# Mean and mean of squares of a norm as two 64-column products in one PSUM bank

## What was changed

Both statistics go to one bank: the mean to partitions 0 to 63 (from the left 64 columns of the matrix), the mean of squares to partitions 64 to 127. Square, variance, logarithm and exponential work on 64 partitions; the exponential and the multiply are issued twice, to write both halves of `R` and `MR`. The fourth bank is no longer used by the norms, and `ss` no longer waits for the chain. The counters `l_rs` and `l_mr` go up by two for each norm, and `lap`, `hn` and `yap` wait for both halves. The diff, without the changed counts in `sc`, `hn` and `yap`:

```diff
@@ -360,6 +360,8 @@
         ps = self.st.enter_context(self.nc.psum_tensor("pR", [128, 3 * 512], F32))
         self.pS = self.st.enter_context(self.nc.psum_tensor("pS", [128, 2048], F32))
         self.pO = self.st.enter_context(self.nc.psum_tensor("pO", [128, 512], F32))
+
+        self.MEAN, self.MSQ = self.pS[0:64, 1024:1536], self.pS[64:128, 1024:1536]
         self.ring = [ps[:, 512 * k:512 * (k + 1)] for k in range(3)]
         self.pT = ps[:, 1024:1536].bitcast(BF16)
         self.XTv = self.XT[:].rearrange("p (j b n) -> p j b n", j=DJ, b=NB)
@@ -463,12 +465,14 @@
                         e.wait_ge(S["zn"], n_zn)
                         e.wait_ge(S["ss_ln"], n_ss)
                     if q:
-                        e.wait_ge(S["l_mr"], q)
+                        e.wait_ge(S["l_mr"], 2 * q)
                 e.wait_ge(S["l_sq"], 8 * q + j + 1)
                 sq = self.SQ["lq", kind, i, j]
-                e.matmul(self.sbank(2), self.ONEM[:], self.lsrc(kind, i, j),
+
+
+                e.matmul(self.MEAN, self.ONEM[:, 0:64], self.lsrc(kind, i, j),
                          start=(j == 0), stop=(j == DJ - 1))
-                e.matmul(self.sbank(3), self.ONEM[:], self.SQB[:, BT * sq:BT * (sq + 1)],
+                e.matmul(self.MSQ, self.ONEM[:, 64:128], self.SQB[:, BT * sq:BT * (sq + 1)],
                          start=(j == 0), stop=(j == DJ - 1)).then_inc(S["filled"], 1)
                 n_ln = q + 1
             elif k == "qk":
@@ -489,7 +493,7 @@
                     if n_sc:
                         e.wait_ge(S["p_exp"], 2 * n_sc)
                 if c == 2 and n_ln:
-                    e.wait_ge(S["l_mr"], n_ln)
+                    e.wait_ge(S["l_mr"], 2 * n_ln)
                 if c >= 3:
                     e.wait_ge(S["zn"], 8 * n + c - 2)
                 elif n:
@@ -502,9 +506,6 @@
             elif k == "ss":
                 _, n, c = p
                 e.wait_ge(S["z_sq"], 8 * n + c + 1)
-                if c == 0:
-                    if n_ln:
-                        e.wait_ge(S["l_mr"], n_ln)
                 if n_ss:
                     e.wait_ge(S["ss_ln"], n_ss)
                 q = self.SQ["qk", n, c]
...
@@ -706,17 +707,20 @@
                 q = self.LQ[kind, i]
                 e.wait_ge(S["filled"], F["lst", kind, i, DJ - 1])
                 if q:
-                    e.wait_ge(S["l_rs"], q)
-                e.activation(self.V1[:], self.sbank(2), AF.Square).then_inc(S["l_m2"], 1)
+                    e.wait_ge(S["l_rs"], 2 * q)
+
+                v = self.V1[64:128, :]
+                e.activation(v, self.MEAN, AF.Square).then_inc(S["l_m2"], 1)
                 e.wait_ge(S["l_var"], q + 1)
-                e.activation(self.V1[:], self.V1[:], AF.Ln).then_inc(S["l_ln"], 1)
+                e.activation(v, v, AF.Ln).then_inc(S["l_ln"], 1)
                 e.wait_ge(S["l_ln"], q + 1)
                 if self.HAP[kind, i]:
                     e.wait_ge(S["h_ap"], self.HAP[kind, i])
                 if self.LAP[kind, i]:
                     e.wait_ge(S["l_ap"], self.LAP[kind, i])
-                e.activation(self.RH if kind == "F" else self.R[:], self.V1[:], AF.Exp,
-                             scale=-0.5).then_inc(S["l_rs"], 1)
+                r = self.RH if kind == "F" else self.R[:]
+                for h in (0, 64):
+                    e.activation(r[h:h + 64, :], v, AF.Exp, scale=-0.5).then_inc(S["l_rs"], 1)
             elif k == "qk":
                 _, n, c = p
                 s = self.SQ[p]
@@ -830,18 +834,17 @@
                 _, kind, i = p
                 q = self.LQ[kind, i]
                 e.wait_ge(S["l_m2"], q + 1)
-                e.scalar_tensor_tensor(self.V1[:], self.sbank(3), 1e-5, self.V1[:],
+                v = self.V1[64:128, :]
+                e.scalar_tensor_tensor(v, self.MSQ, 1e-5, v,
                                        op0=OP.add, op1=OP.subtract).then_inc(S["l_var"], 1)
-                e.wait_ge(S["l_rs"], q + 1)
+                e.wait_ge(S["l_rs"], 2 * q + 1)
                 if self.HAP[kind, i]:
                     e.wait_ge(S["h_ap"], self.HAP[kind, i])
                 if self.LAP[kind, i]:
                     e.wait_ge(S["l_ap"], self.LAP[kind, i])
-                if kind == "F":
-                    e.tensor_tensor(self.MRH, self.sbank(2), self.RH,
-                                    op=OP.mult).then_inc(S["l_mr"], 1)
-                else:
-                    e.tensor_tensor(self.MR[:], self.sbank(2), self.R[:],
+                r, mr = (self.RH, self.MRH) if kind == "F" else (self.R[:], self.MR[:])
+                for h in (0, 64):
+                    e.tensor_tensor(mr[h:h + 64, :], self.MEAN, r[0:64, :],
                                     op=OP.mult).then_inc(S["l_mr"], 1)
             elif k == "lap":
                 _, b, jp = p
...
```

More of the change, by code:

```diff
@@ L851, in dve @@
                     e.wait_ge(S["l_ap"], a - 1)
+                e.wait_ge(S["l_rs"], 2 * self.LQ["A", b] + 2)
                 e.tensor_tensor(tmp, self.asum(b)[:].rearrange("p (j n) -> p j n", j=DJ)[:, 2 * jp:2 * jp + 2, :],
@@ L855, in dve @@
                 e.wait_ge(S["l_mul"], a)
-                e.wait_ge(S["l_mr"], self.LQ["A", b] + 1)
+                e.wait_ge(S["l_mr"], 2 * self.LQ["A", b] + 2)
                 e.tensor_tensor(self.xj(2 * jp, 2 * jp + 2, b), tmp,
@@ L875, in dve @@
                         e.wait_ge(S["filled"], F["w1", n - 1, NPC - 1, "t"])
-                    e.wait_ge(S["l_rs"], self.LQ["F", n] + 1)
+                    e.wait_ge(S["l_rs"], 2 * self.LQ["F", n] + 2)
                     e.wait_ge(S["x2"], 8 * n + 8)
@@ L882, in dve @@
                     e.wait_ge(S["h_mul"], a)
-                    e.wait_ge(S["l_mr"], self.LQ["F", n] + 1)
+                    e.wait_ge(S["l_mr"], 2 * self.LQ["F", n] + 2)
                     e.tensor_tensor(hj, hj, self.MRH, op=OP.subtract).then_inc(S["h_ap"], 1)
@@ L1029, in dve @@
                     e.wait_ge(S["l_ap"], a - 1)
+                    e.wait_ge(S["l_rs"], 2 * self.LQ["Y", b] + 2)
                     e.tensor_tensor(self.TMP[:, BT * (jj % 2):BT * (jj % 2 + 1)], self.x(jj, b),
@@ L1032, in dve @@
                 e.wait_ge(S["l_mul"], a)
-                e.wait_ge(S["l_mr"], self.LQ["Y", b] + 1)
+                e.wait_ge(S["l_mr"], 2 * self.LQ["Y", b] + 2)
                 if u:
```

## The program it belongs to

```python
def _layernorm(x, axis=-1, eps=1e-5):
    m = jnp.mean(x, axis=axis, keepdims=True)
    v = jnp.var(x, axis=axis, keepdims=True)
    return (x - m) / jnp.sqrt(v + eps)
...
    x = L0_attn_x                                     # (8, 2048, 1024)
    x = _layernorm(x + _L0_attn_ref(x, ...), axis=-1) # q * cumsum(k * v) * sigmoid(gate)
    x = _layernorm(x + _L0_ffn_ref(x, ...), axis=-1)
```

## The kernel as it stood

| | before |
|---|---|
| median of 3 runs (lowest to highest) | 1898.6 us (1897.03 to 1947.4) |
| the profiled execution's own time | 1896.93 us |
| its span on the slowest core | 1895.1 us |
| TensorE (PE) busy | 1695.5 us, 89% |
| VectorE (DVE) busy | 965.7 us, 51% |
| ScalarE (ACT) busy | 779.7 us, 41% |
| share of the chain that ended last: PE, DVE, ACT | 71%, 13%, 6% |

### Its profile

How to read it: one execution, slowest core, us unless ns; L and a number is a source line. 1 busy time by engine, 2 the same in 40 slices (tenths; PEclk the granted TensorE clock), 3 DMA queues, 4 the chain that set the end, 5 groups by cost and what they waited for, 6 DMA issues and landing times.

```text
span 1895.1 us, 31369 instructions; the slowest of 8 cores (1891.8 to 1895.1 us)
## 1 busy us (share of the span) xinstructions
PE 1695.5 (89%) x9872; PEld 788.1 (42%) x10064; DVE 965.7 (51%) x1803; ACT 779.7 (41%) x1431; POOL 173.1 (9%) x243
## 2 busy tenths in 40 slices
PE   6989778677998999899989998999889989999995
PEld 2434333243443444344434444444344434444442
DVE  1455564686346832683257227822682458343243
ACT  2445445465334623462345234523462346331211
POOL 3321111111000000000000000000000000000000
PEclk9999899899999999999999999999999999999998
DMA  9920000321663466467545753475346834679992
GB/s 160 167 46 23 11 23 1 79 46 24 110 116 59 82 123 113 85 109 133 101 85 107 128 92 80 90 132 95 80 90 112 141 73 82 115 142 169 159 162 66
DMA packets 40172, 180.57 MB, mean 95 GB/s; under 512 B 4176, under 2 KB 12624, under 8 KB 27344
## 3 DMA queue, kind: packets, MB, share of 16 engines
q0 software_dynamic: 28656, 157.30, 48.4%
q1 hardware_dynamic: 11360, 21.26, 3.5%
HBM read 323.25 MB, written 12.58 MB: 177 GB/s over the span
## 4 chain that ended last, share of the span: by engine, by line
PE 71%; DVE 13%; issue 7%; ACT 6%; DMA 1%; DVEq 1%; ACTq 0%; POOL 0%; POOLq 0%
PE pR L631 31%; PE pR L648 11%; PE pR L448 9%; PE pS L499 6%; ACT P L754 3%; DVE NM L931 3%; PE pR L530 3%; PE pR L617 3%; PE pR L582 2%; PE pS L469 2%; DVE P L945 2%; PE pS L471 1%; DVE PT L953 1%; DMA XT<-xT 1%; PE pO L604 1%
## 5 line engine op out<-in xcount | busy, mean ns | idle before, releaser
L631 PE MATMUL pR<-HN,WA 128*128 128x512 bf16 (+1 forms) x2701 | 612.9, 379 | 3.9 <-ACT GT L779 0.9
L631 PEld LDWEIGHTS pR<-HN,WA 128*128 128x128 bf16 (+1 forms) x2752 | 269.7, 99 | 323.9 <-issue 4.6
L648 PE MATMUL pR<-WA 128*128 128x512 bf16 (+1 forms) x1330 | 366.6, 384 | 9.9 <-issue 6.5
L995 DVE SCALAR_TENSOR_TENSOR WA<-pR,VEC,GT 128x512 bf16<-128x512 f32 (+1 forms) x176 | 132.0, 750 | 385.3 <-PE pR L631 353.7
L779 ACT ACTIVATE GT<-pR,VEC 128x512 bf16<-128x512 f32 (+1 forms) x176 | 120.9, 687 | 483.6 <-PE pR L631 478.5
L448 PE MATMUL pR<-XT,WA 128*128 128x512 bf16 x992 | 251.4, 402 | 24.8 <-DMA XT<-xT 17.3
L754 ACT ACTIVATE P<-pS,NM 128x640 bf16<-128x640 f32 (+4 forms) x256 | 184.0, 723 | 185.5 <-DVE NM L931 132.3
L648 PEld LDWEIGHTS pR<-WA 128*128 128x128 bf16 (+1 forms) x1408 | 121.3, 98 | 161.8 <-issue 47.9
L931 DVE TENSOR_REDUCE NM<-pS 128x1 f32<-128x640 f32 (+4 forms) x256 | 177.0, 733 | 16.6 <-PE pS L570 16.1
L448 PEld LDWEIGHTS pR<-XT,WA 128*128 128x128 bf16 x1024 | 98.6, 102 | 148.1 <-issue 50.9
L582 PE MATMUL pR<-EYE,P 128*128 128x128 bf16 x1120 | 104.6, 219 | 61.7 <-DVE PT L953 40.0
(11 more groups left out here) (87 smaller groups left out, 1569.5 us busy)
## 6 DMA issues: line engine op xcount, KB each, us to landing
WA<-w_i POOLq DMA_DIRECT2D x80, 1024.0 KB, 9.1
WA<-w_i POOLq DMA_DIRECT2D x64, 704.0 KB, 7.5
outT<-SB SPq DMA_DIRECT2D x32, 256.0 KB, 6.4
WA<-wa POOLq DMA_DIRECT2D x7, 1024.0 KB, 46.3
WQKV<-wqkv_i POOLq DMA_DIRECT2D x6, 1024.0 KB, 47.6
WA<-w_i POOLq DMA_DIRECT2D x8, 768.0 KB, 7.8
TAB<-rope SPq DMA_DIRECT2D x8, 512.0 KB, 4.5
x1h<-XT SPq DMA_DIRECT2D x4, 1024.0 KB, 5.0
```

Source lines behind the costliest of these rows:

```text
L631: ins = e.matmul(bank[0:wd, :], self.slot(i)[:, w0 + 128 * j:w0 + 128 * j + wd], self.HN[:, BT * j:BT * (j + 1)], start=(j == 0), stop=(j ...
L648: ins = e.matmul(self.ring[r], self.slot(i)[0:kk, 128 * pc:128 * (pc + 1)], self.hg(pc)[0:kk, :], start=(pc == 0), stop=(pc == NPC - 1))
L995: e.scalar_tensor_tensor(self.hg(c)[0:wd, :], self.ring[self.RB[p]][0:wd, :], self.vec(n // NB, O_B1A + c)[0:wd, :], self.GT[0:wd, g0:g0 + ...
```

## Timing with the edit

Change in run time: +1.0%.

| | before | after |
|---|---|---|
| runs with all cores undisturbed | 1897.0 to 1898.6 us | 1917.7 and 1918.2 us |
| ratio, with its 95% interval | | 1.0105 [1.0076, 1.0134] |
| span of the slowest core | 1895.1 us | 1916.7 us |
| TensorE busy, of the slowest core | 1695.5 us (9872 of 10064 products recorded) | 1721.4 us (all recorded) |
| TensorE busy, six cores with all products recorded | 1710.5 to 1715.2 us | 1714.2 to 1722.9 us |

The change made the kernel slower by 1.05%, some 20 us.

A forecast was written before the change was run, and what follows sets the result against it. TensorE, busy 89% of the span, was taken as the bound. Pairs lose about 2 us, four exposed norms add 3 us, the last 0.7 us: near +5 us; with some change-over perhaps hidden, 1901 us, range 1886 to 1913.

The forecast's parts named there:

- The 64-column products run side by side, but a pair pays the change-over alone: Statistics products on TensorE: 0.22 us plus 0.23 us for way in and back, 0.45 against 0.43 us; 128 pairs lose about 2 us.
- the 27 us of two products side by side: Statistics products on TensorE: 128 times 0.215 us, some 27 us, would go if pairs ran side by side at no other cost.
- The chain grows by a second multiply of 0.69 us; four exposed norms add 3 us, the last norm 0.7 us: Chain of each norm: second multiply of 0.69 us, second exponential beside it; four exposed norms add 3 us, the last 0.7 us.
- The way to be slower that was named: Between 512-column products, no weights loaded ahead: 0.55 us a pair, all 16 chains exposed, 1925 us; slower by over 2% 0.04.

## Afterwards

### Why the prediction was wrong

The forecast was 1901 us, no change; the kernel took 1918 us, 1.05% longer. The main cause is the chain behind each norm, the few small operations that turn the sums into scale and shift. On 64 partitions an exponential takes 627 ns and a multiply 684 ns, as long as on 128 (630 and 692 ns), so doing each twice to fill both halves lengthens the chain: 5.15 to 6.23 us at the norm that was looked at. With the full 128-column products restored and only this chain kept, the kernel took 1923.6 us (1.0140 [1.0111, 1.0169] of before); with the second exponential and the second multiply then taken out, 1901.1 us. So these two instructions, 16 times each, are worth some 20 us.

The Trainium skill, "ScalarE: Activation LUTs", section "Step-by-step: what each stage is for", says that ScalarE passes one element per cycle and lane whatever the function. If a lane is a partition, the partitions in use should not count, and the trace agrees (627 ns at 64 partitions, 630 ns at 128).

Step by step:

- *The 64-column products run side by side, but a pair pays the change-over alone, 0.45 us against 0.43 us.* Right for a pair that stands alone, with a size slightly off: it took as long as before the change, 0.42 us from the last start ahead of it. With two pairs issued together a pair took 0.32 us, and the kernel with the second instructions left out 1885.4 and 1886.5 us, so the change-over of about 0.2 us is why the 27 us of two products side by side did not come. What was left out is that 31 of the 128 pairs stand behind one another in six runs; TensorE's busy time at full clock fell by some 5 us for it.
- *The chain grows by a second multiply of 0.69 us; four exposed norms add 3 us, the last norm 0.7 us.* This is the step that failed, by its size and by what it left out. It put 0.7 us on each of four norms, beside two waits of attention's mask products for the multiply, 8.1 us in all; each of these two grew by 0.6 us. It was overlooked that the first statistics product of the next norm waits for the chain too, by way of the bank that holds the mean, and of ScalarE, where the next squares queue behind the second exponential. Four of these pauses grew by 0.8 to 1.3 us each, 4.2 us in all (1.83 to 3.03 us at the longest), and the sums of squares for q and k waited 3 us more in all. On core 2, which these numbers are from, TensorE's idle time between its first and last product grew by some 9 us instead of 3, and the end behind the last product by 2.3 us instead of 0.7 (0.4 to 2.8 us on the other cores).
- *Nothing was put down for the clock.* This was the second part of the miss. On core 2 the granted clock fell to 0.50 (1.2 GHz) in 12 stretches instead of 4 from 380 us on. TensorE was busy at that level for 83.0 us in all where it had been for 56.5 us, and half of the difference, 13.3 us, is lost: about as much as the pauses themselves. Four of the twelve stretches begin behind the four grown pauses; why the others, behind pauses that (all but one) had not grown, came more often is not shown. It goes mainly with the chain and not with the half-array products: with full products and the long chain a core had 6 to 9 such stretches (clock 0.970 to 0.975 on six cores), with the second instructions left out as well 3 or 4 (0.979 to 0.981). With the half-array products and one exponential and one multiply a norm the cores had 4 to 6 (0.975 to 0.980), so a small part may be theirs.
- *The way to be slower that was named: a dearer change-over between 512-column products, where the next weights can no longer be loaded ahead, and all 16 chains exposed, 1925 us.* The time came near to it by luck. The weights are indeed no longer loaded ahead (the load starts with its product, and not 0.21 us before it), but the pair came to 0.42 us and not to the 0.55 us of this sum; the pauses and the clock took its place.

How the cost of the chain divides into waiting and clock is read from records of single executions and was not tried apart by a run; it differs from core to core (9.4 to 17.5 us of waiting, 5.9 to 17.1 us by the clock, on the six cores with all products recorded). Why a pause of a given length is sometimes followed by the lower clock and sometimes not stays open.

### What to carry to other kernels

Before an operation is cut to half the partitions, look at what it costs by the elements along a partition: here two halves one behind the other took twice the time (1.28 us for two exponentials, 0.63 us for one), and on a chain that holds a bank or an in-order engine all of it may come back as a pause. Follow a chain that grows to every reader that waits for its buffers, not only to those that wait today, and price a grown pause of TensorE with the slower clock behind it. Products on half the array pay for their way in and out, so put several of them behind one another.

### What was unexpected of the hardware

- A pair of 64-column products of 512 columns starts within 0.01 us, yet the change from the full array and back takes about 0.2 us a time: between full products one pair took 0.42 us, two pairs 0.64 us, where a single full product takes 0.22 us. The weights of the first product on either side of the change are loaded at its start and not ahead. The Trainium skill, "TensorE: Matmul & The Clock Gate", section "Measured speedup vs the span model", gives a packed group the time of one product and about 4 ns for each further tile. The starts agree with that; the change from full products and back comes on top of it.
- Pauses of 2.4 us and even 1.8 us were followed by a stretch at 1.2 GHz in some places and not in others of the same length (core 2 after the change: a pause of 1.78 us at 1774 us with one, before the change one of 1.78 us at 1756 us without; in that execution of before, two other cores had a stretch behind this pause).
